# Expert stage in 7 single and 15 double blocks, hidden layer transposed by the product itself, one expert's weights copied to a fixed buffer

### What is the reference?

```python
x = x + window_attention(layernorm_over_channels(x))       # (8, 192, 16, 16), 12 heads, 8x8 windows
t = tokens(x)                                              # 2048 tokens of 192
h = layernorm(t)
score = h @ gate_w + gate_b                                # 6 experts
top, idx = top_k(score, 2); g = softmax(top)
hid = gelu(einsum('nh,ehf->nef', h, w1) + b1)              # 192 -> 768 for each expert
y = einsum('nef,efh->neh', hid, w2) + b2                   # 768 -> 192
t = t + sum_k g[k] * y[idx[k]]                             # the two chosen experts only
out = channels_first(t)
```

### What was edited?

Blocks 0 to 6 stay as they are. The other 30 become 15 double blocks of 256 rows with one expert each. In a double block the weights of the first layer are the stationary side and the 256 rows stream, so that the hidden layer comes out transposed and its 6 transposes fall away; the first layer has 30 matmuls of 256 columns. For that, SyncE copies the expert's three weight parts and their rest (3 x 768 + 768 columns) from SBUF to a fixed buffer in three pieces, each once the same piece of the block before is used. TensorE's order is: row transposes of double block k+1, first layer of k, second layer of k-1. The split of the hidden layer reads a copy in SBUF. The table of blocks is computed in 18 steps instead of 11, and buffers of the attention, the expert and the last stage share memory. 

```diff
-TABLE = 11
+TABLE = 18
+SING, PAIR = 7, 15
+PIECE = 3
+PW = F // PIECE
+WIDE = 2 * P
...
+            def load_weights(p):
+                e = sp.value_load(exp_i[0:1, bass.ds(p + SING, 1)], min_val=0, max_val=E - 1)
+                for q in range(PIECE):
+                    if not isinstance(p, int) or p >= 1:
+                        sp.wait_ge(p_wup, PIECE * p - (PIECE - 1 - q))
+                    sp.dma_start(fix[:, q, 0:3, :]..., w1[:, bass.ds(e, 1), q, 0:3, :]...).then_inc(s_fix[q], 16)
+                    sp.dma_start(fix[0:REST + 2, q, 3, :]..., w1e[:, bass.ds(e, 1), q, :]...).then_inc(s_fix[q], 16)
+
+            def load_pair(p):
+                sp.wait_ge(v_ring, SING + 2 * p)
+                at = sp.value_load(off_i[0:1, bass.ds(p + SING, 1)], min_val=0, max_val=PADROW)
+                for n in range(2):
+                    sp.dma_start(rowin[n][:, :], routed[bass.ds(at + n * P, P), :]).then_inc(s_rowin[n], 16)
...
+            with sp.Fori(2, PAIR - 1) as p:
+                load_weights(p)
+                load_pair(p + 1)
...
+            def wide_gelu(p, q):
+                act.wait_ge(p_wup, PIECE * p + q + 1)
+                if not isinstance(p, int) or p >= 1:
+                    act.wait_ge(v_wlo, PIECE * p - (PIECE - 1 - q))
+                act.activation(wide[:, 2 * q:2 * q + 2, :], up_ps[:, q, :].rearrange("p (f t) -> p f t", f=2),
+                               ACT.Gelu).then_inc(a_wgelu, 1)
+            def wide_hi(p, q, par):
+                act.wait_ge(a_wgelu, PIECE * p + q + 1)
+                act.activation(hTh[par][:, 2 * q:2 * q + 2, :], wide[:, 2 * q:2 * q + 2, :], ACT.Copy).then_inc(a_whi, 1)
+            def wide_hidden(p, par):
+                for q in range(PIECE):
+                    wide_gelu(p, q)
+                    wide_hi(p, q, par)
...
+            def wide_high(p):
+                dve.wait_ge(p_bx, p + SING + 1)
+                if isinstance(p, int) and p == 0:
+                    dve.wait_ge(p_up, SING)
+                else:
+                    dve.wait_ge(p_wup, PIECE * p)
+                first, rest = bank[0][:, 0:WIDE], bank[0][0:REST, WIDE:2 * WIDE]
+                dve.tensor_copy(xh[:, :], first)
+                dve.tensor_copy(xe[0:REST, :], rest)
+                dve.tensor_copy(xm[0:REST, :], rest).then_inc(v_bxh, 1)
+                for n in range(2):
+                    dve.tensor_copy(ring[:, bass.ds(2 * p + SING + n, 1)], rowin[n][:, C:C + 1].bitcast(i32)).then_inc(v_ring, 1)
+            def wide_rest(p):
+                first, rest = bank[0][:, 0:WIDE], bank[0][0:REST, WIDE:2 * WIDE]
+                dve.wait_ge(v_bxh, p + SING + 1)
+                dve.tensor_tensor(xl[:, :], first, xh[:, :].bitcast(f32), ALU.subtract)
+                dve.tensor_tensor(xm[REST:P, :], rest, xm[0:REST, :].bitcast(f32), ALU.subtract).then_inc(v_bx, 1)
+            def wide_blk(p, par, more=True):
+                for q in range(PIECE - 1):
+                    wide_lo(p, q, par)
+                if more:
+                    wide_high(p + 1)
+                wide_lo(p, PIECE - 1, par)
+                if more:
+                    wide_rest(p + 1)
...
+            products = [(xh, 0, P), (xl, 0, P), (xh, 1, P), (xm, 2, P), (xe, 3, REST + 2)]
+            def wide_up(p):
+                pe.wait_ge(v_bx, p + SING + 1)
+                for q in range(PIECE):
+                    pe.wait_ge(s_fix[q], 32 * p + 32)
+                    if not isinstance(p, int) or p >= 1:
+                        pe.wait_ge(a_wgelu, PIECE * p - (PIECE - 1 - q))
...
+                    for f in range(2):
+                        for k, (part, of, rows) in enumerate(products):
+                            ins = mm(up_ps[:, q, f * WIDE:(f + 1) * WIDE], fix[0:rows, q, of, f * P:(f + 1) * P],
+                                     part[0:rows, :], start=k == 0, stop=k == len(products) - 1)
+                    ins.then_inc(p_wup, 1)
+            def wide_rows(p):
+                for n in range(2):
+                    pe.wait_ge(s_rowin[n], 16 * p + 16 * ((SING + 1 - n) // 2 + 1))
+                pe.wait_ge(v_bx, p + SING)
+                for n in range(2):
+                    pe.transpose(bank[0][:, n * P:(n + 1) * P], rowin[n][:, 0:P], ident)
+                    ins = pe.transpose(bank[0][0:REST, WIDE + n * P:WIDE + (n + 1) * P], rowin[n][:, P:C], ident)
+                ins.then_inc(p_bx, 1)
+            def wide_down(p, par, e, halves_=(range(2),)):
+                pe.wait_ge(v_yrow, 2 * p + SING)
+                for half in halves_:
+                    for f in range(FT):
+                        if f % 2 == 0:
+                            pe.wait_ge(v_wlo, PIECE * p + f // 2 + 1)
+                        at = e * (FT * 2 * C) + f * 2 * C
+                        for n in half:
+                            mm(bank_y(n)[:, 0:2 * C], hTh[par][:, f, n * P:(n + 1) * P], w2f[:, bass.ds(at, 2 * C)], ...)
+                            ins = mm(bank_y(n)[:, 0:C], hTl[par][:, f, n * P:(n + 1) * P], w2f[:, bass.ds(at, C)], ...)
+                    ins.then_inc(p_wdn, 1)
...
-            blk(0, 0, 2, 32)
-            blk(1, 1, 2, 32)
-            with pe.Fori(1, (NBLK - 2) // 2) as i:
-                blk(2 * i, 0, 2, 16 * i + 32)
-                blk(2 * i + 1, 1, 2, 16 * i + 32)
...
+            with pe.Fori(1, PAIR // 2) as i:
+                for d in range(2):
+                    e_now = wide_expert(2 * i + d - 1)
+                    wide_rows(2 * i + d + 1)
+                    wide_up(2 * i + d)
+                    wide_down(2 * i + d - 1, 1 - d, e_now)
```

More of the change, by code:

```diff
@@ L97, in program @@
         places = sb("places", [P, 2 * NT + 1], i32)
[L98 to L101, removed]
         gb, lg = sb("gb", [P, EP]), sb("lg", [P, EP])
-        w1h, w1m, w1l = (sb(n, [P, E, F], f32r) for n in ("w1h", "w1m", "w1l"))
-        w1e = sb("w1e", [REST + 2, E, F], f32r)
+        w1 = sb("w1all", [P, E, PIECE, 4, PW], f32r)
+        w1h, w1l, w1m = (w1[:, :, :, n, :] for n in range(3))
@@ L106, in program @@
+        w1e = w1[0:REST + 2, :, :, 3, :]
         w2s = sb("w2s", [P, E * FT, 2 * C], f32r)
         b2all = sb("b2all", [P, E * C])
[L108 to L111, removed]
         ones = sb("ones", [P, P], bf16)
[L113 removed]
         arena = sb("arena", [P, 4 * RC])
[L116 removed]
@@ L128, in program @@
-        b1parts = [w1l[0:E, E - 1 - k, :] for k in range(2)]
-        xin = [sb("xin", [CH, 2, P]), arena[0:CH, RC:RC + 2 * P].rearrange("p (k n) -> p k n", k=2)]
-        xpad = sb("xpad", [P, ROW])
-        xn = xpad[:, 0:C]
[L133 to L137, removed]
+        c_block = arena[0:1, 3 * RC:3 * RC + NUNIT * E].rearrange("p (a b) -> p a b", a=NUNIT)
@@ new lines, in program, with early @@
+        c_upto = arena[0:1, 3 * RC + NUNIT * E:3 * RC + NUNIT * E + E * E].rearrange("p (a b) -> p a b", a=E)
+        c_row = arena[0:1, 3 * RC + (NUNIT + E) * E:3 * RC + (NUNIT + E) * E + NUNIT]
+        c_all = arena[0:1, 3 * RC:3 * RC + (NUNIT + E) * E + NUNIT]
+        ytok = sb("ytok", [P, NT, 2 * CG])
+        with ExitStack() as attention:
+            def early(name, shape, dt=f32):
+                return sb(name, shape, dt, attention)
+            wq, wk, wv = (early(n, [CH, 2, C]) for n in ("wq", "wk", "wv"))
+            wo = early("wo", [CH + 1, 2, 2 * CG])
+            gw = early("gw", [CH, 2, EP])
+            xg = early("xg", [CH, 2, CG])
+            raw1 = [early(f"raw1_{n}", [P, F]) for n in range(2)]
+            raw2 = [early(f"raw2_{n}", [P, FT // 2, C]) for n in range(2)]
+            bias = early("bias", [P, 2, NH, L], bf16)
+            eye = early("eye", [P, P], bf16)
+            earlier = early("earlier", [P, P], bf16)
+            xin0 = early("xin", [CH, 2, P])
+            xpad = early("xpad", [P, ROW])
+            xnT = early("xnT", [CH, 2, P])
+            qT = early("qT", [CH, 2, P])
+            kbd = early("kbd", [CH, 2, 2, 2, L])
+            vbd = [early(f"vbd{n}", [P, 2, NH // 2, 2, HD + 1]) for n in range(2)]
+            soft = early("soft", [P, 3 * NH * L])
+            oT = early("oT", [CH + 1, 2, P])
+            osb = early("osb", [P, C])
@@ new lines, in program, with late @@
+        with ExitStack() as experts_stage:
+            def late(name, shape, dt=f32):
+                return sb(name, shape, dt, experts_stage)
+            fix = late("fix", [P, PIECE, 4, PW], f32r)
+            xh, xl, xm, xe = (late(n, [P, WIDE], f32r) for n in ("xh", "xl", "xm", "xe"))
+            hTh, hTl = ([late(f"{n}{k}", [P, FT, WIDE], f32r) for k in range(2)] for n in ("hTh", "hTl"))
+            ylow = [late(f"ylow{n}", [P, C]) for n in range(2)]
+        with ExitStack() as end:
+            z = [sb(f"z{n}", [P, C], f32, end)[:, :] for n in range(4)]
+            apart = [sb(f"apart{n}", [P, C], f32, end)[:, :] for n in range(len(APART))]
+            oc_more = [sb(f"oc{n}", [CH, 2, 2 * P], f32, end) for n in range(4)]
@@ L138, in program @@
```

(155 more changed lines are left out.)

172 lines of the change are left out of this document (93 added, 79 removed).

### What did one profiled run look like?

How to read it: one execution, slowest core, us unless ns; L and a number is a source line. 1 busy time by engine, 2 the same in 40 slices (tenths; PEclk the granted TensorE clock), 3 DMA queues, 4 the chain that set the end, 5 groups by cost and what they waited for, 6 DMA issues and landing times.

```text
span 363.9 us, 10716 instructions
## 1 busy us (share of the span) xinstructions
PE 322.4 (89%) x3080; PEld 292.3 (80%) x3081; DVE 232.1 (64%) x862; ACT 173.2 (48%) x398; POOL 158.6 (44%) x204
## 2 busy tenths in 40 slices
PE   4999999998898989665799999999999999999236
PEld 4788888787787878552499999999999999999225
DVE  6864478787776868667356666666666666665155
ACT  1442776666575656532144444444444444444125
POOL 0773437675755657446013433333334433333400
PEclk9999999999999999965999999999999999999956
DMA  5864112222322210301111111111111111110096
GB/s 127 218 169 131 56 50 78 80 88 66 108 76 76 76 55 23 121 26 62 35 32 42 43 48 49 43 35 43 43 35 52 45 33 52 45 34 23 22 309 210
DMA packets 25614, 26.94 MB, mean 74 GB/s; under 512 B 4241, under 2 KB 22898, under 8 KB 25594
## 3 DMA queue, kind: packets, MB, share of 16 engines
q1 hardware_dynamic: 21850, 20.20, 19.8%
q0 software_dynamic: 3312, 6.33, 5.1%
q10 hardware_dynamic: 432, 0.15, 0.2%
HBM read 18.05 MB, written 9.08 MB: 75 GB/s over the span
## 4 chain that ended last, share of the span: by engine, by line
PE 48%; DMA 2%; DVE 2%; issue 1%; ACT 1%; POOL 0%; SPq 0%; POOLq 0%; DVEq 0%
PE bank L1080 19%; PE up_ps L1080 18%; PE up_ps L1337 7%; DMA w2s<-made 2%; PE bank L1389 1%; PE bank L1316 1%; PE bank L1317 1%; DVE soft L1065 1%; DMA made<-row,dest 1%; SPq L436 0%; ACT soft L677 0%; ACT raw L718 0%; POOL soft L530 0%; POOL rstd L450 0%; DVE split L1024 0%
## 5 line engine op out<-in xcount | busy, mean ns | idle before, releaser
L535 POOL DMA_INDIRECT made<-row,dest x37 | 36.8, 994 | 97.7 <-DVE row L1033 97.7
L1080 PE MATMUL bank<-w2s,split 128*128 x444 | 72.0, 311 | 1.4 <-DVE split L1024 1.4
L1080 PEld LDWEIGHTS bank<-w2s,split 128*128 128x128 f32 x444 | 64.2, 189 | 1.6 <-issue 1.6
L1024 DVE TENSOR_TENSOR split<-up_ps,split 128x384 fp32r<-128x384 f32 x74 | 37.8, 552 | 41.8 <-ACT split L684 41.8
L677 ACT ACTIVATE soft<-up_ps 128x768 f32<-128x768 f32 x37 | 30.0, 812 | 42.6 <-PE up_ps L1080 42.6
L1080 PE MATMUL up_ps<-w1h,split 128*128 x148 | 41.1, 359 | 1.5 <-DVE split L1019 1.5
L684 ACT ACTIVATE split<-up_ps 128x384 fp32r<-128x384 f32 x74 | 32.3, 489 | 11.3 <-PE up_ps L1337 11.3
L488 POOL DMA_INDIRECT routed<-row,slot x32 | 32.9, 1027 | 9.1 <-issue 9.1
L691 ACT ACTIVATE soft<-bank 128x192 f32<-128x192 f32 x37 | 12.3, 332 | 43.6 <-PE bank L1080 23.0
L1337 PE MATMUL up_ps<-cst,soft 128*128 128x128 f32 x222 | 30.3, 272 | 0.7 <-ACT soft L677 0.7
L530 POOL TENSOR_TENSOR soft<-soft,b2all 128x192 f32<-128x192 f32 x37 | 22.7, 613 | 15.4 <-ACT soft L691 14.6
(11 more groups left out here) (188 smaller groups left out, 729.7 us busy)
## 6 DMA issues: line engine op xcount, KB each, us to landing
row<-routed SPq DMA_DIRECT2D x37, 97.0 KB
raw<-in_w SPq DMA_DIRECT2D x12, 288.0 KB, 4.3
w2s<-made SPq DMA_DIRECT2D x8, 384.0 KB, 7.2
raw<-in_w SPq DMA_DIRECT2D x12, 192.0 KB, 3.6
raw<-in_w SPq DMA_DIRECT2D x6, 384.0 KB
xin<-in_x SPq DMA_DIRECT2D x8, 96.0 KB, 2.0
arena<-in_x SPq DMA_DIRECT2D x8, 96.0 KB, 2.0
out<-arena SPq DMA_DIRECT2D x4, 192.0 KB, 3.1
```

The source lines that it names most:

```text
L535: pool.indirect_dma_start(out=made[:, :], out_offset=bass.IndirectOffsetOnAxis(ap=dest[par][:, :], axis=0), in_=yrow[par][:, 0:C], in_offs ...
L1024: dve.tensor_tensor(hTl[:, 3 * n:3 * n + 3, :], up_ps[:, 2 + n, 0:3 * P].rearrange("p (a b) -> p a b", a=3), hTh[:, 3 * n:3 * n + 3, :].bi ...
L1080: return pe.matmul(o, a, b_, start=start, stop=stop)
```

### What were the times without the change?

| | us |
|---|---|
| median of 3 runs (lowest, highest) | 363.73 (363.37, 368.28) |
| the profiled execution's own time, and its span | 365.68, 363.9 |
| TensorE busy, of the span | 322.4 (89%) |
| VectorE / ScalarE / GpSimd busy | 232.1 / 173.2 / 158.6 |
| high part of half a hidden layer, ScalarE L684, 128x384, mean | 0.489 |
| low part, VectorE L1024, 128x384, mean | 0.552 |
| GELU, ScalarE L677, 128x768, mean | 0.812 |
| scatter of 128 rows, GpSimd L535, mean | 0.994 |
| cast of the transposed rows, VectorE L1013, 128x128, mean | 0.291 |
| table steps such as L1032, L1016 (one element wide), mean | 0.154, 0.135 |

### What was expected?

The row-load loop was to set a 9.8 us period: 13 double blocks plus 14.5 us for the last make 142 us against 128, and 363.7 + 14 + 1 = 379; predicted 378 us, range 368 to 390.

### What happened to the run time?

The kernel now needs 14.8% more time.

The changed kernel takes 418.5 us (median of 10 runs, 412.8 to 422.3) against 363.6 us for the kernel before. The ratio, taken over the faster executions alone, as some of both kernels ran 1 to 2% longer, is 1.148, with a 95% interval of 1.140 to 1.155. The change makes the kernel 15% slower. The profiled execution took 422.1 us, near the top of its spread; its span is 420.3 us.

What follows compares the result with a forecast made beforehand.

Steps and rivals of the forecast that it cites:

- TensorE was the bound before: Expert stage of the kernel before: TensorE alone bounds it, busy from 200 to 300 us, two blocks taking 8.67 us.
- A double block needs 7.8 us of TensorE: TensorE's work per double block: first layer 3.7 us, second layer 3.6, row transposes 0.45; 0.9 us less than two blocks.
- The loop: From first layer k-1's end through ring copies to landed rows: 5.65 us against 3.6 of second layer; period 9.8 us.
- The weight copies: Copies to the fixed buffer: 1.38 MB a double block, 140 GB/s, under 248 reached; rows queueing behind could only lengthen the loop.
- The clock: TensorE after each 2 us idle time: row transposes still priced at 0.45 us and first layer at 3.7.
- The longer table: Table of blocks: seven more steps of about 0.15 us each, adding 1 us.
- The sum: Whole kernel: 363.7 us before, plus 14 for the double blocks and 1 for the table, gives 379 us.
- The other side: Rows return within second layer k-2, TensorE stays full, 15 x 0.9 us go: 351 us; faster by over 2% given 0.09.

### Why was the prediction wrong in size and right in direction?

The main cause of the measured 418.5 us is a loop that the new order closes. The rows of double block k+1 are transposed ahead of first layer k, and can only be loaded once VectorE has read the row numbers of k out of the same buffers, which it does after first layer k-1. That chain takes 6.4 us in the changed kernel, and only one second layer, 3.5 us, hides it. With a second pair of row buffers, which opens the loop and changes nothing in the arithmetic, the kernel took 364.6 us, and with only the row transposes moved behind the first layer 366.4 us: against the kernel before the ratio falls from 1.148 to 1.011 and 1.018, so about nine tenths of the loss are this loop and what it brings with it.

The prediction had this loop and its direction. Two steps failed: it gave the weight copies no price in the loop, and it let the matmuls behind each wait run at full clock.

- **TensorE was the bound before.** Right: no idle time from 200 to 300 us, 8.67 us for two blocks.
- **A double block needs 7.8 us of TensorE, 0.9 less than before.** Right: with the loop open and one weight copy for each piece the period was 7.67 us. The first layer's matmuls came every 0.12 us.
- **The loop takes 5.65 us from the end of a first layer to the landed rows, and the period is 9.8 us.** Right for the loop alone: with the weight copies left out, and where the clock stayed up, the period was 9.7 us. In the changed kernel it is 12.27 us on average: the waits are 2.5 to 3.4 us instead of 2, and row transposes and first layer take 5.8 us instead of 4.15. The two steps below make the difference.
- **The weight copies need 140 GB/s, under what the chip had reached, and rows may queue behind them.** The bandwidth was right (143 GB/s moved, and 252 GB/s with TensorE full when one copy did the work of two), but here a step failed: the queueing was named and put at nothing. It lies in the issuing engine. SyncE needs 4.83 us to issue the six copies of a double block, and the row load stands behind them in its program. At full clock, in the kernel whose waits were filled with other matmuls, the period was 11.1 us instead of the 9.7 us without copies, 1.4 us more; with the copies left out of the changed kernel it fell from 12.27 to 10.43 us, 1.8 less. With the loop open SyncE's cycle of 8.70 us was the bound, and halving the number of copies took the mean period from 8.43 to 7.67 us. The Trainium skill, "Trainium Kernel Development and Optimization", section "Key Constraints", says that issuing from several engines "only saves the sequencer's issue time". The trace agrees that this time can be what counts: the row load was issued 1.51 us after the last copy's issue had ended, though the DMA engines had room.
- **The clock.** The prediction took the matmuls at full clock through an idle time of 2 us in each period; this is the other step that failed. After a wait of 2.8 us the granted clock was 0.50 for 6.1 us, and the matmuls of the first layer came every 0.21 us instead of 0.12. Over thirteen double blocks the low clock cost 1.7 us each (5.8 instead of 4.1 us for row transposes and first layer). Even waits of the length that was predicted would have met it at times: with the copies left out eleven waits were 1.8 to 2.2 us long, and the low clock came after four of them. With the wait filled by other matmuls the clock stayed at 0.99 and the period fell from 12.27 to 11.25 us, 1.0 us (the kernel took 400.8 us in one run, of which the shorter periods explain 12 of the 18 us). That is less than the 1.7, since a slow first layer hides SyncE's issues, which then cost nothing. So the two shares don't add up one by one: 1.0 us comes back with the clock alone, 1.8 with the copies alone, some 2.5 with both.
- **The longer table costs 1 us.** Too small: the 18 steps took 1.95 us more than the 11, and the first transposes came 2.1 us later after the last matmul of the attention stage. TensorE was idle for 3.4 us of that stretch, where filling matmuls had reached just far enough before, and the first blocks ran at a clock of 0.55, another 3.3 us. That the longer table brings all of this is likely and not shown, as no run took it away.
- **The sum.** Twelve periods at 12.27 instead of 9.8 us are 30 us, the start 4 to 5, and the first time round the loop, where only a single block's second layer stands beside it, some 3.5 us more (7.1 us from one row transposes to the next, against 3.6 with a second pair of row buffers). 379 + 38 = 417, against 418.5 measured. The 128 us that the prediction took for the same blocks before is 130 by its own 8.67 us for two (15 x 8.67); with it the sum is 415.
- **The other side, 351 us if the rows came in time.** With a second pair of row buffers the rows came in time, and the kernel took 364.6 us, for two reasons that were not seen: SyncE's issues held the period at 8.43 us, and the start of the stage is slower. With one copy for each piece as well, in place of two, it took 360.2 us, just 0.7% less than the kernel before. With no copies at all the period was the same 7.67 us and the kernel took 357.2 us, so what is missing there lies outside the steady part; 4.1 us of it are the slower start.

### What carries over to other kernels?

When work is reordered, write down for every single-buffered tile what must happen between its release and its next use, in engine order, and compare that chain with the work that is left beside it; here the place of one step, the row transposes, made the difference between 418.5 and 366.4 us. Price a wait on TensorE twice, once as idle time and once for the matmuls behind it at the low clock. And add up an issuing engine's DMA instructions for a period as for any other engine, with the register reads between them: six copies and two loads filled 8.7 us of SyncE though the DMA engines had room (their busy share was 0.59, and 0.69 once half the copies were gone).

### What did the runs show of the hardware that was not expected?

- **Issue time of a DMA.** On SyncE a copy of 384 KB over 128 partitions takes 0.53 us to issue, one of 66 KB over 66 partitions 0.80 to 0.88 us, more for a sixth of the bytes; one of 512 KB over 128 partitions comes every 1 us (three in 2.88). From the end of the last copy's issue to the row load that follows, with its register read, it was 1.5 us, and 1.9 us in the kernel with two pairs of row buffers; from the end of the ring copies to the load, with nothing else to issue, 0.84 us.
- **A slower stretch that paid part of itself back.** Filling the wait with other matmuls raised the clock from 0.84 to 0.99 on average over the double blocks, and gave 1.0 us a period instead of the 1.7 us that row transposes and first layer gained, as the row load was then issued 2.06 us after the ring copies instead of 1.48.
- **The clock after nearly equal waits.** With the weight copies left out, eleven waits for the rows were 1.8 to 2.2 us long. Four were followed by the low clock (periods of 11.1 to 11.4 us) and seven by the full clock (9.7 to 9.8 us); the length didn't decide it, as the low clock came after waits of 1.80 and 2.09 us and the full clock after 2.23. The waits of 2.5 to 4.8 us in the changed kernel were all followed by the low clock, and those of 0.2 to 1.3 us with the transposes behind the first layer by none.
